# Layer-norm output on ScalarE, a statistics step behind the next maximum, and a two-tensor clamp in an attention loop

## The chip, the cores and the metric

One core of a Trainium2 chip runs one launch of the kernel. The metric is the device time of the launch in microseconds (us). Each engine has its own instruction stream and they meet only at semaphores: PE is TensorE (PEld its weight loads), DVE is VectorE, ACT is ScalarE, POOL is GpSimd, SP is SyncE, which here only issues DMAs.

## What is computed

A decoder layer in float32 on x of shape (16, 128, 256): 16 batch elements of 128 tokens. Each batch element is one **block** b of one 128-partition tile.

```python
x = layernorm(x + attention(x))                # the stage that is changed
x = layernorm(x + long_convolution(ctx, x))    # 16 heads, each a step of the second stage
x = layernorm(x + mixture_of_experts(x))       # third stage
# attention: 16 heads of 16; keys and values outside the 32 kept tokens are masked to zero
scores = einsum('bqhd,bkhd->bhqk', q, k) * scale
out = einsum('bhqk,bkhd->bqhd', softmax(scores), v) @ Wo + bo
# layernorm: (x - mean) / sqrt(var + 1e-5)
```

Masked keys have score 0, so the softmax maximum is at least 0: the kernel takes the negated maximum of the 32 kept scores per head and clamps it with min(., 0).

## The kernel before

The attention stage runs one step for each block, software pipelined. In step b the engines work on different blocks; all buffers named with j are double, the others single.

- PE, in this order: `scores(b+2)` (L599, needs the key tile `kbd` of that block and the queries), `weigh(b+1)` (L615, probabilities times values), `project(b)` (L630, needs `attnT` from ACT), `turn_x1(b-2)` (L638, transposes x1 into `p_x`; it waits for `x1_ready` and for `x1q_ready >= b-2`, since `p_x` is single), `turn_scores(b+2)` (L609), `turn_attn(b+1)` (L622).
- DVE: `chase(b+2)` is the row maximum (L933, `mx`), the clamp (L936, `negm`) and the shifted scores (L940); `normalise(b+1)` is L949, L952 and L954 (`attn`); `layer1(b)` adds the residual (L963, `res`), takes `bn_stats` (L965, `stats`), writes the normalised x1 of block b-1 (`x1_out`, L978, `x1r`), and aggregates the statistics of block b (`bn_aggr`, L970, `mv`).
- ACT: `attn_out(b)` (L1311, `attnT`), `queries_out(b+3)` (L1296), `x1q_copy(b-3)` (L1315, two copies out of `p_x`), `zero_share(b+2)` (L1301), `exps(b+2)` (L1307).
- POOL: it waits for `s_done >= b+2` and `res_ready >= b`; then `norm(b-1)` (L1488 `vare` = var + eps; L1490 `rstd` = that to the power -0.5), which waits for `mv_ready >= b`; then `blocks(b+3)` (L1474, the key tile `kbd` for the scores of block b+3) and `residual(b+1)` (L1483, `xbo`).
- SP: stores x1 of each block to memory (`x1d`); `x1_out(b)` waits until the store of block b-2 has landed.

Steps 0 to 2 and 13 to 15 are written out, the ten between run in a hardware loop of two steps per pass. Early in the stage POOL also issues two large DMAs that write zeros over the routing buffer `xsd` (L1509).

After step 15 comes the junction with the second stage. POOL, in steps 14 and 15, runs `norm(13)`, `residual(15)`, `multiply(0,0)` (L1522), `norm(14)`, `multiply(0,1)`, `norm(15)`. PE runs `turn_x1(14)`, the convolution `convolve(0,0)` (L674 to L676), `turn_x1(15)`, `convolve(0,1)`. ACT ends with:

```python
            steps(a, step, first=3, last=3)
            a.wait_ge(x1T_done, B - 2)
            x1q_copy(B - 3)
            for b in (B - 2, B - 1):
                a.wait_ge(x1T_done, b + 1)
                x1q_copy(b)
```

DVE starts the second stage (`products`, L1007) when all 16 `x1q_copy` are done. From there each head is `multiply` on POOL, `convolve` on PE, `products` on DVE, a wrap on ACT, and `turn_back` (L693) on PE. `load_head(2)` on SP, which brings the operands of head 2, waits for `conv_done >= 2`, so for `convolve(0,1)`.

Of the kernel before, what the change touches and what calls it, by code (L numbers as in the profile page):

```python
# [8 lines left out]
ALU = mybir.AluOpType  # L9
ACT = mybir.ActivationFunctionType  # L10
AX = mybir.AxisListType

P = 128
B, S, D = 16, 128, 256
C = D // P
NH, HD = 16, 16
# [26 lines left out]
C_ID, C_TRI, C_IOTA, C_HM, C_ONES, C_N = 0, 128, 256, 288, 296, 424  # L43
# [12 lines left out]
def decoder_layer(nc, x, constb, xT, ctxd, ker, skip, Wq, Wk, Wv, Wo, cols, rows, consts, gate, w13, w2, sw13, sw2, out):  # L56
    with ExitStack() as ctx:
        def sb(name, shape, dt=F32):
            return ctx.enter_context(nc.sbuf_tensor(name, shape, dt))
# [4 lines left out]
        def sem(name):  # L64
            return ctx.enter_context(nc.semaphore(name))


        cst = sb("cst", [P, C_W])
# [16 lines left out]
        chosenT = sb("chosenT", [B, P])  # L85
        chosen = sb("chosen", [P, B])
        place = sb("place", [P, B])
        half = sb("half", [P, 2])


        xbo = [sb(f"xbo{j}", [P, D]) for j in range(2)]
# [14 lines left out]
        mv = [sb(f"mv{j}", [P, 2]) for j in range(2)]  # L106
        vare = sb("vare", [P, 1])
        rstd = [sb(f"rstd{j}", [P, 1]) for j in range(2)]


        x1r = [sb(f"x1r{j}", [P, D]) for j in range(2)]
# [188 lines left out]
        mv_ready = sem("mv_ready")  # L300
        pool = sem("pool")
        rstd_ready = sem("rstd_ready")
        x1_ready = sem("x1_ready")
        out_sem = sem("out_sem")
        x1T_done = sem("x1T_done")
# [77 lines left out]
        def steps(eng, step, n=B, first=2, last=2, ways=2):  # L383

            for b in range(first):
                step(b, b % ways)
            assert (n - first - last) % ways == 0
            with eng.Fori(0, (n - first - last) // ways) as i:
                for k in range(ways):
                    step(i * ways + (first + k), (first + k) % ways)  # L390
            for b in range(n - last, n):
                step(b, b % ways)
# [18 lines left out]
        def known(b):  # L411
            return isinstance(b, int)
# [462 lines left out]
        def _(v):  # L875
# [11 lines left out]
            for r in range(4):  # L887
                v.memset(vbd[32 * r:32 * r + 32, :, :, r, HD:HD + 1], 1.0)
            v.memset(half[:, 0:1], EPS)
            v.memset(half[:, 1:2], -0.5).then_inc(setup, 1)  # L890
            v.wait_ge(cst_in, 48)
            v.tensor_scalar(bqs[:, :], colb[:, 0:C], SCALE, None, ALU.mult).then_inc(setup, 1)
# [32 lines left out]
            last.then_inc(val_out, 1)  # L925


            def chase(b, j):

                v.wait_ge(s_done, b + 1)  # L930
                if not (known(b) and b < 1):
                    v.wait_ge(negm_ready, b)
                v.tensor_reduce(mx[:, :], p_s[:, :].rearrange("p (h k) -> p h k", k=KEEP), AX.X, ALU.max,  # L933
                                negate=True).then_inc(mx_ready, 1)
                v.wait_ge(mx_ready, b + 1)
                v.tensor_scalar(negm[j][:, :], mx[:, :], 0.0, None, ALU.min).then_inc(negm_ready, 1)  # L936
                v.wait_ge(negm_ready, b + 1)
                if not (known(b) and b < 1):
                    v.wait_ge(t_done, b)
                v.tensor_tensor(shifted[:, :].rearrange("p (h k) -> p h k", k=KEEP),  # L940
                                p_s[:, :].rearrange("p (h k) -> p h k", k=KEEP),
                                negm[j][:, :].rearrange("p (h o) -> p h o", o=1).to_broadcast([P, NH, KEEP]),
                                ALU.add).then_inc(shifted_ready, 1)
# [14 lines left out]
            def layer1(b, j):  # L958
                v.wait_ge(xbo_ready, b + 1)
                v.wait_ge(y_done, b + 1)  # L960
                if not (known(b) and b < 2):
                    v.wait_ge(x1_ready, b - 1)
                v.tensor_tensor(res[j][:, :], p_proj, xbo[j][:, :], ALU.add).then_inc(res_ready, 1)  # L963
                v.wait_ge(res_ready, b + 1)
                v.bn_stats(stats[:, :], res[j][:, :]).then_inc(stats_ready, 1)  # L965
                v.wait_ge(stats_ready, b + 1)

                if not (known(b) and b == 0):
                    x1_out(b - 1, 1 - j)
                v.bn_aggr(mv[j][:, :], stats[:, :]).then_inc(mv_ready, 1)  # L970

            def x1_out(b, j):
                v.wait_ge(rstd_ready, b + 1)
                if not (known(b) and b < 2):

                    v.wait_ge(x1_stored[j], (b - j) * 8)
                    v.wait_ge(x1T_done, b - 1)
                v.tensor_scalar(x1r[j][:, :], res[j][:, :], mv[j][:, 0:1], rstd[j][:, 0:1], ALU.subtract,  # L978
                                ALU.mult).then_inc(x1_ready, 1)

            chase(0, 0)
            chase(1, 1)
# [2 lines left out]
            def step(b, j):  # L985
                if not known(b) or b + 2 < B:
                    chase(b + 2, j)
                if not known(b) or b + 1 < B:
                    normalise(b + 1, 1 - j)
                layer1(b, j)  # L990
            steps(v, step, first=3, last=3)
            x1_out(B - 1, 1)

            def window(ap, n):

# [256 lines left out]
        def _(a):  # L1252
# [41 lines left out]
            def queries_out(b, j):  # L1294

                a.copy(qT[j][:, :, :], qall[:, :, b * S:(b + 1) * S] if known(b) else qall[:, :, bass.ds(b * S, S)]  # L1296
                       ).then_inc(q_out, 1)
# [5 lines left out]
            def exps(b, j):  # L1303
                a.wait_ge(t_done, b + 1)
                if not (known(b) and b < 1):
                    a.wait_ge(o_done, b)
                a.activation(probs[:, :, :], p_t[:, :, :], ACT.Exp).then_inc(p_ready, 1)  # L1307
# [5 lines left out]
            def x1q_copy(b):  # L1313
                for lo, n in ((0, HEAD), (HEAD, WRAP - HEAD)):
                    last = a.copy(x1q[:, :, :, lo:lo + n, one(b)].rearrange("p h c i o -> p c h (i o)"),  # L1315
                                  p_x[:, :, :].rearrange("p c (h i) -> p c h i", i=HEAD)[:, :, :, 0:n])
                last.then_inc(x1q_ready, 1)
            queries_out(0, 0)
            queries_out(1, 1)
            zero_share(0, 0)  # L1320
# [5 lines left out]
            def step(b, j):  # L1326
                def has(d):
                    return not known(b) or b + d < B
                if not (known(b) and b < 3):
                    a.wait_ge(x1T_done, b - 2)  # L1330
                attn_out(b, j)
                if has(3):
                    queries_out(b + 3, 1 - j)
                if not (known(b) and b < 3):
                    x1q_copy(b - 3)
                if has(2):
                    zero_share(b + 2, j)
                    exps(b + 2, j)
            steps(a, step, first=3, last=3)
            a.wait_ge(x1T_done, B - 2)  # L1340
            x1q_copy(B - 3)
            for b in (B - 2, B - 1):
# [112 lines left out]
        def _(g):  # L1455
# [30 lines left out]
            def norm(b, j):  # L1486
                g.wait_ge(mv_ready, b + 1)
                g.tensor_tensor(vare[:, :], mv[j][:, 1:2], half[:, 0:1], ALU.add).then_inc(pool, 1)  # L1488
                g.wait_ge(pool, b + 1)
                g.tensor_tensor(rstd[j][:, :], vare[:, :], half[:, 1:2], ALU.pow).then_inc(rstd_ready, 1)  # L1490

            for q in range(4):
                g.wait_ge(xall_in[q], 16)
# [204 lines left out]
```

## Time and profile before

| | us |
|---|---|
| three timed runs | 453.89, 454.05, 456.14 (median 454.05) |
| profiled execution, its own time | 458.5 |
| its span in the trace | 456.8 |
| attention stage (first scores to last x1 transposed) | about 51.9 to 133.8 |
| second stage, 16 heads | about 134 to 224 |
| busy: PE 85%, DVE 61%, POOL 51%, ACT 35% | |

The span is what the rows below are placed in; the launch's own time lies 1.7 us above it. Shares of busy time are means over stages with different limits, so the rows below are read by stage. In the timeline, a row gives start, duration, engine, line, operation, tiles, and in brackets the idle time before it and what released it.

### The profile page before, as it was taken

What the parts mean: (1) busy time and instruction counts of PE and PEld (TensorE: products, weight loads), DVE (VectorE), ACT (ScalarE), POOL (GpSimd) and SP (SyncE); (2) the same over time, 40 slices, a digit from 0 to 9 for tenths busy, and PEclk for the clock granted to TensorE, in tenths of its full rate; (3) what the DMA queues carried; (4) which work ended last, traced back from release to release, by engine and by line L of the source; (5) the groups of instructions that cost most, each with busy time, mean ns of one, the idle gap of its engine ahead of it and who ended that gap; (6) DMA issues with size and microseconds to landing.
All of it is one profiled execution on the core that took longest, in us unless ns stands there. A gap on an engine that the chain in (4) does not pass through costs nothing.

```text
span 456.8 us, 8425 instructions
## 1 busy us (share of the span) xinstructions
PE 388.2 (85%) x2062; PEld 277.4 (61%) x2063; DVE 278.4 (61%) x796; ACT 157.7 (35%) x469; POOL 233.7 (51%) x414
## 2 busy tenths in 40 slices
PE   2699698798979999999778999569989999999671
PEld 1275386577747888888645777356657666666320
DVE  6710469688966877777649744226656666665081
ACT  0312524445431111111316444225445544454043
POOL 2201335455487988887111677704454545455182
PEclk9989879999999999999988999969999999999996
DMA  8930099410025555655174544222333333332492
GB/s 259 326 92 1 0 256 243 92 34 27 30 79 149 154 161 160 163 158 152 52 193 121 144 136 132 102 58 81 117 94 104 106 113 102 106 103 82 152 337 99
DMA packets 41667, 57.90 MB, mean 127 GB/s; under 512 B 5312, under 2 KB 35168, under 8 KB 41648
## 3 DMA queue, kind: packets, MB, share of 16 engines
q1 hardware_dynamic: 32384, 31.34, 24.1%
q0 software_dynamic: 7600, 23.19, 17.8%
q10 hardware_dynamic: 1664, 3.15, 1.9%
q8 instruction: 9, 0.15, 0.1%
q14 instruction: 10, 0.08, 0.1%
HBM read 31.00 MB, written 22.92 MB: 118 GB/s over the span
## 4 chain that ended last, share of the span: by engine, by line
PE 58%; DVE 11%; DMA 10%; POOL 7%; issue 7%; SPq 2%; ACT 2%; DVEq 0%; ACTq 0%; POOLq 0%
PE p_t L824 10%; POOL xsd L1603 7%; PE p_o L693 6%; PE p_kv L803 5%; PE p_qs L803 4%; DMA x1d<-x1r 3%; PE p_qs L813 2%; PE p_x L796 2%; PE p_qs L599 2%; PE p_kv L674 2%; DMA xall<-in_x_dram 2%; DVE mx L933 2%; PE p_qs L675 2%; PE p_qs L676 2%; PE p_qs L674 2%
## 5 line engine op out<-in xcount | busy, mean ns | idle before, releaser
L1522 POOL TENSOR_TENSOR room<-ctxr 128x320 f32<-128x320 f32 x64 | 51.8, 830 | 9.1 <-DMA toe<-kerd 5.0
L1621 POOL DMA_INDIRECT ypd<-room,idr x47 | 45.8, 974 | 17.7 <-issue 14.0
L824 PE MATMUL p_t<-roomy,room 88*128 x188 | 52.2, 400 | 1.2 <-ACT room L1430 0.5
L824 PEld LDWEIGHTS p_t<-roomy,room 88*128 88x128 f32 x188 | 32.1, 189 | 15.8 <-issue 12.9
L1202 DVE TENSOR_TENSOR rest<-p_x,w13room 128x256 f32<-128x256 f32 x47 | 19.9, 424 | 30.2 <-ACT w13room L1418 30.2
L1603 POOL DMA_INDIRECT xsd<-xall,pos x32 | 31.8, 994 | 10.0 <-issue 8.6
L1612 POOL TENSOR_TENSOR share<-room,cst 128x1 f32<-128x1 f32 x47 | 8.7, 185 | 50.8 <-DVE room L1198 36.6
L1474 POOL TENSOR_TENSOR kbd<-shared_room,cst 128x512 f32<-128x512 f32 x16 | 16.7, 1048 | 32.1 <-ACT shared_room L1283 22.2
L719 PE MATMUL p_kv<-sw13s,w13room 128*128 128x352 bf16 x96 | 30.6, 330 | 0.0
L719 PE MATMUL p_qs<-sw13s,w13room 128*128 128x352 bf16 x96 | 30.5, 328 | 0.0
L1430 ACT COPY room<-p_qs 88x256 f32<-88x256 f32 x47 | 17.3, 367 | 36.6 <-PE p_qs L813 36.6
L1360 ACT COPY x2T<-p_x 128x256 f32<-128x256 f32 x16 | 6.0, 372 | 65.9 <-PE p_x L702 65.9
L796 PE MATMUL p_x<-cst,room 128*128 128x128 f32 x94 | 18.7, 281 | 9.2 <-DMA room<-xsd 9.2
L803 PE MATMUL p_kv<-w13room 128*128 x144 | 26.0, 318 | 0.0
L1198 DVE TENSOR_SCALAR room<-p_t,share 128x256 f32<-128x256 f32 x47 | 22.7, 483 | 5.2 <-PE p_t L824 2.6
L758 PE MATMUL p_t<-sw2s,shT 128*128 128x256 f32 (+1 forms) x96 | 24.7, 395 | 0.0
L803 PE MATMUL p_qs<-w13room 128*128 x138 | 24.3, 313 | 0.0
L1488 POOL TENSOR_TENSOR vare<-mv,half 128x1 f32<-128x1 f32 x16 | 3.0, 189 | 36.0 <-DVE mv L970 33.6
L599 PE MATMUL p_qs<-kbd,qT 128*128 128x256 f32 x64 | 18.9, 421 | 2.9 <-ACT qT L1296 1.9
L813 PE MATMUL p_qs<-cst,room 128*88 128x128 f32 x94 | 18.3, 275 | 3.5 <-issue 3.5
L1418 ACT CAST w13room<-p_x 128x256 bf16<-128x256 f32 x47 | 17.5, 371 | 9.5 <-PE p_x L796 9.5
L1207 DVE TENSOR_TENSOR w13room<-rest,w13room 128x256 bf16<-128x256 f32 x47 | 20.0, 425 | 0.5 <-ACT w13room L1422 0.5
(247 smaller groups left out, 945.8 us busy)
## 6 DMA issues: line engine op xcount, KB each, us to landing
room<-xsd SPq DMA_DIRECT2D x47, 129.0 KB, 2.1
w13room<-ypd SPq DMA_DIRECT2D x16, 256.0 KB, 6.0
xsd<-room POOLq DMA_DIRECT2D x1, 3096.0 KB, 17.4
ctxr<-in_ctx_dram SPq DMA_DIRECT2D x16, 192.0 KB, 2.4
xsd<-room POOLq DMA_DIRECT2D x1, 2967.0 KB, 30.5
w13room<-in_w_dram POOLq DMA_DIRECT2D x16, 176.0 KB, 3.3
roomy<-in_w_dram POOLq DMA_DIRECT2D x8, 352.0 KB, 4.3
w13room<-in_xT_dram ACTq DMA_DIRECT2D x4, 512.0 KB, 5.5
```

The costliest lines, as they stand in the source:

```text
L599: last = pe.matmul(p_s[:, c * 256:(c + 1) * 256], qT[j][:, c, :], kbd[j][:, c, :, :], start=True, stop=True)
L693: last = pe.matmul(p_back[:, c * P:(c + 1) * P], shares(prod[j], c, s), ident, start=(s == 0), stop=(s == DIAG + TURNS - 1), is_transpose= ...
L719: last = pe.matmul(p, xp[j][:, q, c, :], sw13s[:, c, k * SI:(k + 1) * SI], start=(q == 0 and c == 0), stop=(q == 2 and c == C - 1))
L758: last = pe.matmul(p_z, shT[0:n, k, :], sw2s[0:n, k, :], start=(k == 0), stop=(k == 2))
L796: last = pe.transpose(p_xs[:, c, :], xs[j][:, c * P:(c + 1) * P], ident)
L803: last = pe.matmul(p_ab[j], xp[j][:, q, c, :], w13s[:, c, bass.ds(e, 1), :].rearrange("p o n -> p (o n)"), start=(q == 0 and c == 0), stop ...
L813: last = pe.transpose(p_hid[:, k, :], hid[j][:, k * KI:(k + 1) * KI], ident)
L824: last = pe.matmul(p_ye, hidT[j][:, k, :], w2s[:, bass.ds(e, 1), k, :].rearrange("p o n -> p (o n)"), start=(k == 0), stop=(k == 1))
L1198: v.tensor_scalar(ys[j][:, :], p_ye, share[k][:, 0:1], None, ALU.mult).then_inc(ys_ready, 1)
L1522: last = g.tensor_tensor(kv[f][:, c, :, :, :], a0, a1, ALU.mult)
L1603: g.indirect_dma_start(xsd, bass.IndirectOffsetOnAxis(pos[:, n:n + 1], 0), x2all[:, b, :], None).then_inc(scattered[k], 16)
L1621: g.indirect_dma_start(ypd, bass.IndirectOffsetOnAxis(idr[k][:, 0:1], 0), ys[k % 2][:, :], None).then_inc(ys_stored[k % 2], 16)
```

## The change

Three edits. `x1_out` moves from DVE to ACT as an Identity activation with scale `rstd` and bias `shift1` = -mean * rstd; it stands at the end of ACT's step b for block b-1, and the one of block 15 stands right behind the last step, so ahead of `x1q_copy(13)`. POOL's `norm` gets two more operations to make that bias. `bn_aggr` of block b-1 moves out of `layer1` and into `chase(b+2)`, between the maximum and the clamp. The clamp is a `tensor_tensor` minimum with a column of `cst` that holds 0, broadcast over the heads, in place of a `tensor_scalar`.

```diff
 # vector
+            def spread(b, j):
+                v.bn_aggr(mv[j][:, :], stats[:, :]).then_inc(mv_ready, 1)
             def chase(b, j):
+                if not (known(b) and b < 3):
+                    v.wait_ge(stats_ready, b - 2)
                 v.wait_ge(s_done, b + 1)
...
                                 negate=True).then_inc(mx_ready, 1)
+                if not (known(b) and b < 3):
+                    spread(b - 3, 1 - j)
                 v.wait_ge(mx_ready, b + 1)
-                v.tensor_scalar(negm[j][:, :], mx[:, :], 0.0, None, ALU.min).then_inc(negm_ready, 1)
+                v.tensor_tensor(negm[j][:, :], mx[:, :], cst[:, C_N:C_N + 1].to_broadcast([P, NH]), ALU.min
+                                ).then_inc(negm_ready, 1)
...
                 v.wait_ge(res_ready, b + 1)
+                if not (known(b) and b < 1):
+                    v.wait_ge(mv_ready, b)
                 v.bn_stats(stats[:, :], res[j][:, :]).then_inc(stats_ready, 1)
-                v.wait_ge(stats_ready, b + 1)
-                if not (known(b) and b == 0):
-                    x1_out(b - 1, 1 - j)
-                v.bn_aggr(mv[j][:, :], stats[:, :]).then_inc(mv_ready, 1)
-            def x1_out(b, j):
-                v.wait_ge(rstd_ready, b + 1)
-                if not (known(b) and b < 2):
-                    v.wait_ge(x1_stored[j], (b - j) * 8)
-                    v.wait_ge(x1T_done, b - 1)
-                v.tensor_scalar(x1r[j][:, :], res[j][:, :], mv[j][:, 0:1], rstd[j][:, 0:1], ALU.subtract,
-                                ALU.mult).then_inc(x1_ready, 1)
...
                 if not known(b) or b + 2 < B:
                     chase(b + 2, j)
+                else:
+                    v.wait_ge(stats_ready, b)
+                    spread(b - 1, 1 - j)
...
-            x1_out(B - 1, 1)
+            v.wait_ge(stats_ready, B)
+            spread(B - 1, 1)
 # scalar
+            def x1_out(b, j):
+                a.wait_ge(shift1_ready, b + 1)
+                if not (known(b) and b < 2):
+                    a.wait_ge(x1_stored[j], (b - j) * 8)
+                    a.wait_ge(x1T_done, b - 1)
+                a.activation(x1r[j][:, :], res[j][:, :], ACT.Identity, bias=shift1[j][:, 0:1], scale=rstd[j][:, 0:1]
+                             ).then_inc(x1_ready, 1)
...
                     exps(b + 2, j)
+                if not (known(b) and b < 1):
+                    x1_out(b - 1, 1 - j)
             steps(a, step, first=3, last=3)
+            x1_out(B - 1, 1)
             a.wait_ge(x1T_done, B - 2)
             x1q_copy(B - 3)
 # gpsimd
             def norm(b, j):
                 g.wait_ge(mv_ready, b + 1)
                 g.tensor_tensor(vare[:, :], mv[j][:, 1:2], half[:, 0:1], ALU.add).then_inc(pool, 1)
+                if not (known(b) and b < 1):
+                    g.wait_ge(shift1_ready, b)
+                g.tensor_tensor(negmean[:, :], mv[j][:, 0:1], half[:, 2:3], ALU.mult).then_inc(negmean_ready, 1)
                 g.wait_ge(pool, b + 1)
                 g.tensor_tensor(rstd[j][:, :], vare[:, :], half[:, 1:2], ALU.pow).then_inc(rstd_ready, 1)
+                g.wait_ge(negmean_ready, b + 1)
+                g.wait_ge(rstd_ready, b + 1)
+                g.tensor_tensor(shift1[j][:, :], negmean[:, :], rstd[j][:, :], ALU.mult).then_inc(shift1_ready, 1)
```

One `memset` at the start fills the column of -1 that `negmean` needs.

## Rows read from the trace of the kernel before

**Rows 1.** Windows: busy us of each engine (instructions), PEclk, DMA share, GB/s; second stage.

```profile
160.00:222.00 62.00, 61.38 (x376) 50.72 (x375) 47.45 (x143) 8.85 (x44) 47.51 (x72) 1.00 0.54 150
```

**Rows 2.** Timeline of one pass of the loop, two steps, chosen rows.

```profile
103.67 1.13 PE L599 MATMUL p_qs<-kbd,qT 128*128 128x256 f32 x4 [0.23 <-issue]
...
104.92 0.69 DVE L933 TENSOR_REDUCE mx<-p_qs 128x16 f32<-128x512 f32 x1 [0.65 <-PE p_qs L599]
105.21 1.05 POOL L1474 TENSOR_TENSOR kbd<-shared_room,cst 128x512 f32<-128x512 f32 x1
...
105.65 0.64 DVE L936 TENSOR_SCALAR negm<-mx 128x16 f32<-128x16 f32 x1
...
108.17 1.03 PE L599 MATMUL p_qs<-kbd,qT 128*128 128x256 f32 x4
...
109.27 0.18 DVE L970 BATCH_NORM_AGGREGATE mv<-stats 128x2 f32<-128x6 f32 x1
109.36 0.66 DVE L933 TENSOR_REDUCE mx<-p_qs 128x16 f32<-128x512 f32 x1
...
109.62 0.19 POOL L1488 TENSOR_TENSOR vare<-mv,half 128x1 f32<-128x1 f32 x1 [2.68 <-DVE mv L970]
...
109.89 0.55 POOL L1490 TENSOR_TENSOR rstd<-vare,half 128x1 f32<-128x1 f32 x1
110.06 0.17 DVE L936 TENSOR_SCALAR negm<-mx 128x16 f32<-128x16 f32 x1
...
110.40 1.05 POOL L1474 TENSOR_TENSOR kbd<-shared_room,cst 128x512 f32<-128x512 f32 x1
...
112.54 1.13 PE L599 MATMUL p_qs<-kbd,qT 128*128 128x256 f32 x4 [0.27 <-issue]
```

**Rows 3.** Timeline, the wait for x1's store and the scores behind it.

```profile
87.21 0.41 DVE L978 TENSOR_SCALAR x1r<-res,mv,rstd 128x256 f32<-128x256 f32 x1 [0.92 <-DMA x1d<-x1r]
...
90.52 1.03 PE L599 MATMUL p_qs<-kbd,qT 128*128 128x256 f32 x4
```

**Rows 4.** Groups by line with shapes, the operation on ACT nearest to the moved one.

```profile
L1451 ACT ACTIVATE xall<-shared_room,nm,rs 128x256 f32<-128x256 f32 x6 | 3.3, 593 | 1.3 <-POOL nm L1577 1.3
```

**Rows 5.** Timeline at the kernel's end, DVE beside POOL.

```profile
435.31 0.66 DVE L1237 TENSOR_TENSOR shared_room<-w13room,shared_room 128x512 f32<-128x512 f32 x1
435.49 0.56 POOL L1570 TENSOR_SCALAR nm<-mv 128x2 f32<-128x2 f32 x1 [0.31 <-DVE mv L1248]
```

**Rows 6.** Timeline from the last scores to the first products.

```profile
120.99 1.10 PE L599 MATMUL p_qs<-kbd,qT 128*128 128x256 f32 x4
...
127.59 1.62 POOL L1522 TENSOR_TENSOR room<-ctxr 128x320 f32<-128x320 f32 x2
...
131.40 0.44 PE L638 MATMUL p_x<-cst,x1r 128*128 128x128 f32 x2 [1.55 <-DVE x1r L978]
...
131.99 0.19 POOL L1488 TENSOR_TENSOR vare<-mv,half 128x1 f32<-128x1 f32 x1
...
133.83 0.81 ACT L1315 COPY roomy<-p_x 128x256 f32<-128x256 f32 x2 [1.15 <-PE p_x L638]
...
134.68 0.49 DVE L1007 TENSOR_TENSOR room<-p_kv,roomy 128x320 f32<-128x320 f32 x1 [1.43 <-ACT roomy L1315]
```

**Rows 7.** Timeline, head 2 on PE.

```profile
142.55 0.78 PE L674 MATMUL p_kv<-room,toe 128*128 128x320 f32 x2 [1.10 <-issue]
```

**Rows 8.** Idle PE (timeline), and the clock granted behind it (windows).

```profile
226.37 0.59 PE L711 MATMUL p_y<-gw,x2T 128*128 128x16 f32 x4 [2.61 <-DVE logit L1046]
...
227.00:228.00 1.00, 1.00 (x7) 0.56 (x6) 0.15 (x2) 0.00 (x0) 0.69 (x2) 0.72 0.09 25
228.00:229.00 1.00, 1.00 (x5) 0.55 (x4) 0.49 (x2) 0.00 (x0) 0.05 (x1) 0.50 0.39 130
...
230.00:231.00 1.00, 0.54 (x4) 0.20 (x2) 0.52 (x1) 0.75 (x2) 0.79 (x2) 0.58 0.32 110
...
443.05 1.98 PE L866 MATMUL p_x<-w13room,cst 128*128 128x512 f32 x4 [2.24 <-DMA w13room<-ypd]
```

More of the change, by code:

```diff
@@ L87, in decoder_layer @@
         place = sb("place", [P, B])
-        half = sb("half", [P, 2])
+        half = sb("half", [P, 3])
         xbo = [sb(f"xbo{j}", [P, D]) for j in range(2)]
@@ L108, in decoder_layer @@
         rstd = [sb(f"rstd{j}", [P, 1]) for j in range(2)]
+        negmean = sb("negmean", [P, 1])
+        shift1 = [sb(f"shift1{j}", [P, 1]) for j in range(2)]
         x1r = [sb(f"x1r{j}", [P, D]) for j in range(2)]
@@ L302, in decoder_layer @@
         rstd_ready = sem("rstd_ready")
+        negmean_ready = sem("negmean_ready")
+        shift1_ready = sem("shift1_ready")
         x1_ready = sem("x1_ready")
@@ L889, in _ @@
             v.memset(half[:, 0:1], EPS)
+            v.memset(half[:, 2:3], -1.0)
             v.memset(half[:, 1:2], -0.5).then_inc(setup, 1)
```

## The prediction, made before the changed kernel was run

> **What bounds the kernel now.** I read the windows by stage first, then the timeline of one loop pass, then the waits on stores, then the junction with the second stage. From 142.55 us on PE has no gaps: in the second stage it is busy 61.38 of 62.00 us [rows 1]. So whatever the attention stage and the junction gain or lose up to that row arrives in the total, and nothing of it is absorbed later.
>
> In the attention loop a pass of two steps takes 112.54 - 103.67 = 8.87 us, 4.43 a step [rows 2]. The cycle that sets it runs between PE and DVE: scores of a block, maximum, clamp, shifted scores, normalising of the block before, its transposition, next scores. POOL's key tile is ready well ahead: it starts at 105.21, ends at 106.26, and its scores start at 108.17. What lengthens one of the two steps is the clamp: 0.64 us where it meets the key tile on POOL, 0.17 us where it does not; the long one ends at 106.29, with the key tile [rows 2].
>
> **Clamp.** In the loop 0.47 us in one step of two could be saved. The clamp becomes a two-input operation of the same size; nearest price 0.17 us, its own unheld row. The trace shows such an operation (both inputs in SBUF) colliding too: L1237 runs from 435.31 to 435.97 and POOL's L1570, issued 0.18 us after it, lasts until 436.05, 0.56 us [rows 5]. The Trainium skill's page "SBUF — State Buffer", section "Who interferes with whom", says the same for both directions: a VectorE instruction with two SBUF inputs contends with a GpSimd instruction that reads SBUF. By it the new form alone would save nothing where key tile and clamp still meet. Whether they meet is decided by the next edit, so both prices stay in the range: 0 and 0.47 us in a step.
>
> **Statistics step behind the next maximum.** The aggregation lasts 0.18 us, and a following independent instruction starts 0.09 us after it [rows 2]: instructions without a wait between them overlap by about 0.08. Behind a maximum of 0.69 it starts 0.61 after that one's start, and the clamp had to wait for the maximum's end (0.70 after its start) anyway, so on DVE it costs 0 to 0.1. The cost is at POOL: norm(b-1) waits for this aggregation, and the key tile of block b+3 is queued behind norm(b-1). What is late next is thus the scores of block b+3. Cycle through POOL, from rows 2: scores to maximum 1.25 (104.92 - 103.67); maximum to aggregation 0.61; aggregation to `vare` 0.35 (109.62 - 109.27); `vare` to key tile before 0.78 (110.40 - 109.62). New in that stretch are `negmean` and `shift1`, each priced as `vare` at 0.19, 0.15 by overlap. `vare` to `rstd` takes 0.30 in place of 0.27; `shift1` waits for `rstd`'s end, 0.55 + 0.08; then 0.15 to the key tile: 1.08. Key tile 1.05, hand-over to PE 0.05. Sum 1.25 + 0.61 + 0.35 + 1.08 + 1.05 + 0.05 = 4.39 us, every step. The PE-DVE cycle would fall to about 4.2 (8.87 less 0.47, halved), so the POOL cycle sets the pace: 4.39 against 4.43. The clamp now ends before `vare` starts (maximum + 0.9 against + 0.96), so it is not held; its gain is real, and is eaten by the later key tile.
>
> Seven steps lie between the scores at 90.52 and the last at 120.99: 30.47 before [rows 3, 6], 7 x 4.39 = 30.7 after, **+0.3**. Bounds for the POOL sum: 4.25 (the small operations hide) to 4.6 (each new wait on POOL adds its 0.08, and contention the rest), -0.7 to +1.7 over seven steps.
>
> **x1 on ACT.** DVE loses 0.41 us a step [rows 3], mostly time in which it waits for the scores anyway (0.65 idle at 104.92) [rows 2]: 0. ACT gains 0.59 each [rows 4], about 0.50 to the next instruction. It stands between `exps` and `attn_out`; attnT is half a microsecond later but `project` is reached only after `scores` and `weigh` on PE, over 1 us later. ACT is 35% busy. Identity and Exp already follow each other on ACT before the loop (L1283, L1301) with no table load between them. Cost in the loop 0. The stores: x1_out waits for a store twice under the zeroing DMAs, the second time until 87.21 [rows 3]. Now ACT stands there, and queued behind it are attn_out and with it `project`, instead of DVE's maximum. From release to the next-but-one scores it was 90.52 - 87.21 = 3.31; now x1_out, attnT, project, the transpositions come to about 3, and the POOL cycle allows little more: **-0.2**; if the earlier stores also land earlier, up to -1.0, if not 0.
>
> **The junction.** Here the move costs. x1_out(15) is now in front of x1q_copy(13) in ACT's queue. turn_x1(14) on PE waits for x1q_copy(13), since p_x is single; behind turn_x1(14) in PE's queue stand convolve(0,0), turn_x1(15) and convolve(0,1); the first products wait for x1q_copy(15). In the old order x1q_copy(13) waited only for PE. Counted from the last scores S = 120.99 [rows 6], old: turn_x1(14) at S+10.41, norm(15) at S+11.00, products at S+13.69. New, on POOL: multiply(0,0) about where it was (S+6.6: the aggregation no longer stands behind x1r, -0.33; two more small operations, +0.30), +1.62, norm(14) 1.08, multiply(0,1) 1.62, less overlap: norm(15) at about S+10.85. Then `shift1` 0.93 later, 0.19 long: x1_out(15) from S+12.0 to S+12.6, x1q_copy(13) 0.81 [rows 6], turn_x1(14) at S+13.35. That is **+2.95** for turn_x1(14) and all behind it. The path to head 2 had 1.10 us of slack on PE (idle before 142.55) [rows 7], while head 2's load, behind convolve(0,1), moves by about 1.6: from head 2 on **+1.85**. Bounds 1.2 (POOL earlier by 0.6) and 2.5.
>
> **PE's clock.** PE will be idle between turn_x1(13), which ends at about S+8.9, and S+13.35: 4.4 us. After an idle of 2.61 us the granted clock fell from 1.0 to 0.5 (from 2.4 to 1.2 GHz) at about 227.6 and rose again at about 230.8, with PE busy most of the time between [rows 8]. After 2.24 us (before 443.05) the trace shows no fall. An idle of 4.4 us is longer than either. If the clock is down for 3.3 us of work, as there, 1.6 us are lost; if it is down until all the work on the path is through (turn_x1(14), convolve(0,0), turn_x1(15), convolve(0,1), about 4 us at full speed), up to 4. The row is the nearer: **+1.9**, or 0 if the clock stays.
>
> **Sum.** +0.3 - 0.2 + 1.85 + 1.9 = +3.85. Against the profiled execution: its own time 458.5 (span 456.8) becomes 462.3 (460.6). The median of the timed runs, 454.05, lies 4.4 below the profiled execution; the difference is put on it: **457.8 us**. The `memset` at the start lies under the input loads: 0.
>
> **Rivals.**
> 1. The clock stays up through the gap. For: the 2.24 us idle without a fall. Against: the gap is twice as long. +1.95: 456.0.
> 2. The POOL cycle is slower than counted: 4.6 a step instead of 4.39, as the register-valued waits of `negmean` and `shift1` are not free. For: three waits more on one queue. Against: `vare` to `rstd`, with a wait of that kind, took 0.27 for 0.19 of work. With 7 steps +1.5: 459.3.
> 3. Other side, faster: the key tile is not late and the loop runs at the PE-DVE cycle, 4.2 a step, 7 x 4.2 = 29.4, -1.1; ahead of the stores two held clamps are free, -0.9, and the stores land earlier, -0.5; and ACT reaches x1q_copy(13) no later than before. It decides where the POOL stretch (1.08 + 1.05) is shorter by 0.2 a step. For: DVE is relieved of 0.41 us a step and POOL is 51% busy. Against: the order of the queues, which no duration changes. -2.5 and neither junction nor clock cost: 451.5. With the junction's cost kept, it is no change.
>
> **Chances.** Forecast 0.58; rival 1 0.20; rival 2 0.14; rival 3 0.08. About 0.5%, 2.3 us, is what a measurement of this kernel can tell from no change: 451.8 to 456.3. Slower: the forecast and rival 2, 0.68, after 0.04 of the forecast's lower end falls within 0.5%. Same: rival 1 and that end, 0.24. Faster: 0.08. Range: from the low end of the loop (-0.7), stores at -0.5 and rival 1 at its low end of +1.2, that is 454.1, to 460.1 (rival 2 with most of the junction's and the clock's upper ends, +0.65 and +0.3). The likeliest case's own range is 456.3 to 459.3.
>
> **What the profile after would show.** Right: every clamp in the loop near 0.17 and none at 0.6; `vare` 0.95 after the maximum's start, key tile about 2.0 after it, PE idle before L599 with POOL's L1474 as releaser, pass of 8.8; x1_out on ACT at 0.5 to 0.6 and no table load; at the junction ACT idle before x1r of block 15 behind `shift1`, then three x1q copies in a row behind it, PE idle for over 4 us before L638, and a granted clock of 0.5 at the first convolutions; the second stage as long as before from head 2 on. Wrong: clamps still at 0.6 in the loop (then the key tile was not late); PE released by DVE or ACT before L599; `turn_x1` of block 14 no later after the last scores than 10.4; a clock of 1.0 in the first convolutions. Most likely to spoil the number is the clock: it is worth half of the forecast.

## The result and the profile after

The changed kernel takes 458.44 us (median of 10 runs, 457.18 to 459.38), the kernel before 455.55 us (10 runs beside them, 453.22 to 457.76). The ratio is 1.006, with a 95% interval of 1.0033 to 1.0088: **2.9 us slower**. The forecast was 457.8 us, slower with a chance of 0.68. Executions over 1.5% above the fastest of the same kernel are left out of every ratio here.

The profiled execution of the changed kernel took 459.2 us, its span is 457.2. That is only 0.4 above the span of before, so the two spans say little by themselves. They are cut into stretches at rows that both traces have. S8 is the start of the scores of block 8, S15 of the last scores, and "head 2" is the start of its first convolution.

| stretch, us | before | after | difference |
|---|---|---|---|
| start to scores of block 2 (same code) | 61.38 | 61.46 | +0.08 |
| block 2 to S8 (the two waits on stores) | 29.14 | 27.14 | -2.00 |
| S8 to S15 (seven steps of the loop) | 30.47 | 31.12 | +0.65 |
| S15 to head 2 (junction) | 21.56 | 25.59 | +4.03 |
| block 2 to head 2, sum | 81.17 | 83.85 | +2.68 |
| head 2 to the end (same code) | 314.25 | 311.89 | -2.36 |

The last stretch has no edit in it. Over the fourteen traces of this study it varies between 311.5 and 315.3 us, and the first one between 58.1 and 61.5. So a single span can't tell a change of 2.7 us, and the medians and the stretches in between have to. A small part lies outside the span: the launch's own time is 2.0 to 2.1 us above it in every execution of the changed kernel, and 1.7 us in the mean of those of before. So 0.3 of the 2.9 us is in no stretch, and no run shows what it is.

**Loop.** Timeline of one step after the change, POOL, DVE and the scores (answers to [rows 2]):

```profile
93.11 1.13 PE L603 MATMUL p_qs<-kbd,qT 128*128 128x256 f32 x4 [0.40 <-POOL kbd L1489]
...
94.36 0.69 DVE L943 TENSOR_REDUCE mx<-p_qs 128x16 f32<-128x512 f32 x1 [1.36 <-PE p_qs L603]
...
94.97 0.17 DVE L934 BATCH_NORM_AGGREGATE mv<-stats 128x2 f32<-128x6 f32 x1
95.08 0.17 DVE L948 TENSOR_TENSOR negm<-mx,cst 128x16 f32<-128x16 f32 x1
95.29 0.19 POOL L1503 TENSOR_TENSOR vare<-mv,half 128x1 f32<-128x1 f32 x1 [1.72 <-DVE mv L934]
...
95.57 0.55 POOL L1508 TENSOR_TENSOR rstd<-vare,half 128x1 f32<-128x1 f32 x1
...
96.26 0.19 POOL L1511 TENSOR_TENSOR shift<-negmean,rstd 128x1 f32<-128x1 f32 x1
...
96.40 1.05 POOL L1489 TENSOR_TENSOR kbd<-shared_room,cst 128x512 f32<-128x512 f32 x1
...
97.51 1.13 PE L603 MATMUL p_qs<-kbd,qT 128*128 128x256 f32 x4 [0.20 <-POOL kbd L1489]
...
102.01 1.13 PE L603 MATMUL p_qs<-kbd,qT 128*128 128x256 f32 x4 [0.40 <-POOL kbd L1489]
```

The reader follows one circle: scores, maximum, statistics, four small operations on POOL, key tile, next scores 0.06 us behind its end. The releaser of the scores is now POOL's key tile; before, that tile lay finished for 1.91 us when its scores began (106.26 to 108.17 in [rows 2]). The clamp takes 0.17 or 0.18 us in every step of the loop and is over, at 95.25, before POOL's `vare` starts at 95.29. A pass of two steps takes 8.90 us, against 8.78 and 8.87 in the two passes of before that were compared.

**Stores.** Timeline around the two waits on stores of x1, first before, where [rows 3] has the second wait only:

```profile
79.47 1.03 PE L599 MATMUL p_qs<-kbd,qT 128*128 128x256 f32 x4
82.67 0.41 DVE L978 TENSOR_SCALAR x1r<-res,mv,rstd 128x256 f32<-128x256 f32 x1 [2.74 <-DMA x1d<-x1r]
...
86.25 1.12 PE L599 MATMUL p_qs<-kbd,qT 128*128 128x256 f32 x4 [0.26 <-issue]
```

Then after the change (answers to [rows 3]):

```profile
79.40 1.13 PE L603 MATMUL p_qs<-kbd,qT 128*128 128x256 f32 x4 [0.22 <-POOL kbd L1489]
79.48 0.60 ACT L1328 ACTIVATE x1r<-res,shift,rstd 128x256 f32<-128x256 f32 x1 [0.20 <-DMA x1d<-x1r]
...
84.20 1.12 PE L603 MATMUL p_qs<-kbd,qT 128*128 128x256 f32 x4 [0.69 <-POOL kbd L1489]
85.39 0.60 ACT L1328 ACTIVATE x1r<-res,shift,rstd 128x256 f32<-128x256 f32 x1 [1.82 <-DMA x1d<-x1r]
...
86.39 1.12 PE L634 MATMUL p_qs<-roomy,attnT 128*128 128x256 f32 x4 [0.23 <-ACT attnT L1316]
...
88.60 1.13 PE L603 MATMUL p_qs<-kbd,qT 128*128 128x256 f32 x4 [0.16 <-POOL kbd L1489]
```

The second wait holds ACT for 1.82 us and the next scores still come 4.40 us after the last (84.20 to 88.60), a step like any other. Right behind x1_out in ACT's queue stands `attn_out`, which PE needs late in its step; `zero_share` comes 0.7 us after the clamp (87.08 against 86.34) instead of 0.05, and the next scores don't wait for it. The first wait is where the stretch gets shorter: its step took 6.78 us before (79.47 to 86.25) and takes 4.80 now (79.40 to 84.20).

**Junction.** Timeline from the last scores to head 2 (answers to [rows 6, 7]):

```profile
119.72 1.13 PE L603 MATMUL p_qs<-kbd,qT 128*128 128x256 f32 x4 [0.31 <-POOL kbd L1489]
...
128.08 0.38 PE L642 MATMUL p_x<-cst,x1r 128*128 128x128 f32 x2
...
131.49 0.19 POOL L1511 TENSOR_TENSOR shift<-negmean,rstd 128x1 f32<-128x1 f32 x1
131.72 0.60 ACT L1328 ACTIVATE x1r<-res,shift,rstd 128x256 f32<-128x256 f32 x1 [2.08 <-POOL shift L1511]
132.22 0.78 ACT L1320 COPY roomy<-p_x 128x256 f32<-128x256 f32 x2
133.14 0.66 PE L642 MATMUL p_x<-cst,x1r 128*128 128x128 f32 x2 [4.68 <-ACT roomy L1320]
...
138.33 0.49 DVE L1012 TENSOR_TENSOR room<-p_kv,roomy 128x320 f32<-128x320 f32 x1 [8.89 <-ACT roomy L1320]
...
145.31 0.78 PE L678 MATMUL p_kv<-room,toe 128*128 128x320 f32 x2
```

Windows of the same stretch: length, then busy us and instructions of PE, PEld, DVE, ACT, POOL, the granted clock of PE, DMA share, GB/s.

```profile
131.00:132.00 1.00, 0.00 (x0) 0.00 (x0) 0.00 (x0) 0.28 (x1) 0.54 (x2) 0.94 0.00 0
132.00:133.00 1.00, 0.00 (x0) 0.00 (x0) 0.00 (x0) 1.00 (x3) 0.97 (x2) 0.50 0.00 0
...
137.00:138.00 1.00, 1.00 (x5) 0.80 (x4) 0.00 (x0) 0.52 (x2) 0.82 (x2) 0.50 0.00 0
138.00:139.00 1.00, 1.00 (x3) 0.64 (x3) 0.67 (x2) 0.30 (x2) 0.80 (x2) 0.65 0.03 8
```

PE stands idle for 4.68 us, with x1 of block 14 ready, because the copy that would free `p_x` is queued behind the normalising of block 15, which itself waits for POOL. In the last 1.3 us of the idle, at 131.9, the granted clock falls from 1.0 to 0.5, 2.4 to 1.2 GHz, and it is back only at 138.7, 6.8 us later. One pair of transpositions takes 0.66 us there and 0.38 at full clock.

### The profile page after: what moved, and what is told of

Its sections match the earlier page's. It is cut to its first block, busy times and chain, and to the rows that moved or that the text cites. A ratio compares the mean times of both kernels' runs of the same rounds, so it can differ in the third digit from the quotient of the medians.

```text
span 457.2 us, 8484 instructions
## 1 busy us (share of the span) xinstructions
PE 391.4 (86%) x2062; PEld 280.7 (61%) x2063; DVE 267.8 (59%) x781; ACT 164.3 (36%) x485; POOL 237.8 (52%) x446
## 4 chain that ended last, share of the span: by engine, by line
PE 60%; POOL 16%; DVE 7%; issue 6%; DMA 5%; ACT 2%; SPq 1%; POOLq 0%; ACTq 0%; DVEq 0%
PE p_t L828 11%; POOL xsd L1624 7%; PE p_o L697 6%; PE p_kv L807 5%; PE p_qs L807 5%; PE p_qs L603 4%; POOL kbd L1489 3%; PE p_qs L817 3%; DVE mx L943 2%; PE p_x L800 2%; PE p_kv L678 2%; DMA xall<-in_x_dram 2%; PE p_qs L680 2%; PE p_qs L679 2%; PE p_qs L678 2%
## 5 line engine op out<-in xcount | busy, mean ns | idle before, releaser
L943 DVE TENSOR_REDUCE mx<-p_qs 128x16 f32<-128x512 f32 x16 | 11.1, 691 | 24.0 <-PE p_qs L603 24.0
L762 PEld LDWEIGHTS p_t<-sw2s,shT 128*128 128x128 f32 (+1 forms) x96 | 18.9, 205 | 3.1 <-issue 0.3
```

What stands on the lines that cost most here:

```text
L762: last = pe.matmul(p_z, shT[0:n, k, :], sw2s[0:n, k, :], start=(k == 0), stop=(k == 2))
```

## The experiments

Twelve kernels ran, in three groups of four; those of a group ran on one chip beside the kernel before, whose median over all executions was 455.63, 456.65 and 455.28 us. In the table "trace" is the stretch from block 2 to head 2 less the 81.17 us of before, and "timed" is the ratio and what it makes on 455.5 us.

| kernel | group | S8 to S15 | S15 to head 2 | trace, us | timed ratio [95%] | timed, us |
|---|---|---|---|---|---|---|
| e1_copy_first | 1 | 31.15 | 22.43 | -0.4 | 0.9981 [0.9956, 1.0005] | -0.9 |
| e2_pe_filler | 1 | 31.15 | 23.36 | +0.5 | 0.9993 [0.9965, 1.0021] | -0.3 |
| e3_key_first | 1 | 28.79 | 25.19 | -0.1 | 0.9998 [0.9961, 1.0035] | -0.1 |
| e4_both | 1 | 28.79 | 21.79 | -4.3 | 0.9879 [0.9848, 0.9910] | -5.5 |
| e5_clamp_alone | 2 | 31.09 | 21.59 | +2.8 | 0.9997 [0.9958, 1.0036] | -0.1 |
| e6_spread_back | 2 | 31.32 | 25.36 | +3.9 | 1.0120 [1.0047, 1.0193] | +5.5 |
| e7_norm_first | 2 | 29.50 | 20.93 | -2.3 | 0.9992 [0.9956, 1.0029] | -0.4 |
| e8_spread_alone | 2 | 29.30 | 21.14 | -2.5 | 1.0000 [0.9968, 1.0032] | 0.0 |
| c9_after_again | 3 | 31.09 | 24.74 | +2.1 | 1.0088 [1.0054, 1.0122] | +4.0 |
| c10_both_again | 3 | 28.81 | 22.21 | -3.3 | 0.9964 [0.9921, 1.0006] | -1.6 |
| c11_norm_first_again | 3 | 28.77 | 20.93 | -4.4 | 0.9969 [0.9929, 1.0009] | -1.4 |
| c12_clamp_back | 3 | 31.04 | 26.13 | +3.4 | 1.0108 [1.0049, 1.0166] | +4.9 |

The traces of e5, e6 and e7 hold something that the others don't: PE's clock fell already in a wait on a store, for 6.8 us in e5 and 3.4 us in e6 and e7. In e7 it fell 0.9 us behind an idle of 2.53 us:

```profile
87.03 1.27 PE L634 MATMUL p_qs<-roomy,attnT 128*128 128x256 f32 x4 [2.53 <-ACT attnT L1318]
...
89.80 1.77 PE L603 MATMUL p_qs<-kbd,qT 128*128 128x256 f32 x4
```

It makes S8 to S15 too long in these three rows, since the step behind S8 took 4.93, 5.28 and 4.99 us there, against 4.25 to 4.52 in the other traces. The traced execution of e5 took 460.43 us, the longest of its twelve, and its +2.8 isn't used.

Trace and timing differ by an offset that goes with the group: timed less trace is -1.2 to 0.0 in group 1, +1.6 to +2.5 in group 2 (without e5), +1.5 to +3.0 in group 3. There is one profile of before for all groups, and its sum stands for another chip's. Inside a group the offset varies by 1.2, 0.9 and 1.4 us. Some pairs agree closely: c10 against c9 is -5.4 by the trace and -5.6 timed, e4 against e1 -3.9 and -4.6, c12 against c9 +1.3 and +0.9. So kernels are compared inside a group where that can be, and with before by the ratio. The means of all executions that the ratios use put e1, e2 and e4 at 1.0005, 1.0019 and 0.9906 of before, 0.0024 to 0.0027 above the ratios of the table; in groups 2 and 3, and for e3, the two agree within 0.0015. About 1 us of what e1, e2 and e4 gain in the last column thus hangs on how the executions are averaged.

### e1_copy_first: the order of ACT's queue at the junction

The changed kernel with one call moved:

```diff
             steps(a, step, first=3, last=3)
-            x1_out(B - 1, 1)
             a.wait_ge(x1T_done, B - 2)
             x1q_copy(B - 3)
+            x1_out(B - 1, 1)
```

> The changed kernel with one line moved on ACT: x1q_copy(13) ahead of x1_out(15). Theory A (the order at the junction plus the clock behind its gap cost about 4 us up to head 2): turn_x1 of block 14 starts about 9.9 us after the last scores (13.4 in the changed kernel), PE has no gap over 2 us there, the granted clock stays 1.0, products start near +13.9 (18.6), head 2 near +21.6 (25.6): 4 us less than the changed kernel, about 0.998 of the kernel before. Rival B (the junction's wait is hidden by POOL's multiply and head 2's loads anyway): head 2 moves by under 1 us, the total stays at 1.006.

Head 2 comes at S15 + 22.43 instead of + 25.59: 3.16 us of the junction hang on the place of this one call; the same move gives 3.40 from e3 to e4 and 2.53 from c9 to c10. But two details were missed. `turn_x1(14)` came at S15 + 10.75, not + 9.9. And the clock fell all the same. Timeline and windows:

```profile
130.51 0.41 PE L642 MATMUL p_x<-cst,x1r 128*128 128x128 f32 x2 [2.01 <-ACT roomy L1320]
```

```profile
132.00:133.00 1.00, 1.00 (x3) 0.31 (x1) 0.00 (x0) 1.00 (x3) 0.92 (x2) 0.51 0.00 0
...
134.00:135.00 1.00, 1.00 (x3) 0.62 (x2) 0.26 (x1) 0.71 (x2) 1.00 (x2) 0.50 0.81 262
```

The copy of block 13 still stands behind x1_out of block 14 in step 15, and that one waits for POOL; so PE idles for 2.01 us, and the clock falls 1.5 us after the end of that idle, with PE busy again. It is down for 3.4 us, half as long as after. Head 2 is 0.8 us later than the 21.6 expected, and both misses are in it; how much each has wasn't taken apart.

### e2_pe_filler: the clock alone

The changed kernel plus ten matmuls whose result nobody uses, on PE, just before `turn_x1(14)`:

```diff
+            for _ in range(10):
+                pe.matmul(p_8[:, 0:256], ident, cst[:, 0:256], start=True, stop=True)
```

> The changed kernel with ten matmuls into an unused PSUM bank on PE between turn_x1(13) and turn_x1(14), some 4.3 us of work in a gap of 4.7; their results are not read. It parts the clock from the wait. Theory A: turn_x1 of block 14 stays at +13.4 after the last scores, the granted clock stays 1.0 in the convolutions, products near +16.7 in place of 18.6, the total 1.9 us under the changed kernel. Rival C (the clock's fall costs nothing that counts, since head 2 waits for loads): the total stays at the changed kernel's.

```profile
126.60 4.48 PE L669 MATMUL p<-cst 128*128 128x256 f32 x20
...
131.46 0.41 PE L642 MATMUL p_x<-cst,x1r 128*128 128x128 f32 x2 [0.38 <-ACT roomy L1322]
...
134.76 0.49 DVE L1014 TENSOR_TENSOR room<-p_kv,roomy 128x320 f32<-128x320 f32 x1 [7.03 <-ACT roomy L1322]
```

```profile
132.00:134.00 2.00, 2.00 (x10) 1.40 (x10) 0.00 (x0) 0.80 (x3) 0.18 (x1) 1.00 0.66 202
```

`turn_x1(14)` comes at S15 + 13.44, as in the changed kernel (13.42): the order is untouched. From it to the first products it takes 3.30 us, against 5.19 after (133.14 to 138.33) and 3.28 before [rows 6]. Head 2 comes at 23.36 against 25.59. So the junction's 4.03 us split into 2.23 for the clock and 1.80 for the order (23.36 - 21.56). Work that does nothing makes the kernel faster: 0.9993 of before, where the changed kernel is at 1.006 and 1.0088.

### e3_key_first: POOL's queue in the loop

The changed kernel, with the key tile ahead of the statistics work:

```diff
+                if b + 3 < B: blocks(b + 3, 1 - j)
                 g.wait_ge(res_ready, b)
                 norm(b - 1, 1 - j)
-                if b + 3 < B: blocks(b + 3, 1 - j)
```

> The changed kernel with POOL's key tile for block b+3 issued ahead of norm(b-1) instead of behind it. Theory A (the loop's pace is set by maximum, statistics, norm, key tile, scores): PE waits no more for the key tile, a pass of two steps falls from 8.9 to about 8.5, clamps stay at 0.17, last scores 1.4 us earlier counted from the store wait, total 1.4 us under the changed kernel, the junction unchanged. Rival D (PE and DVE set the pace anyway): pass stays at 8.8 to 8.9, total unchanged.

```profile
92.89 1.13 PE L603 MATMUL p_qs<-kbd,qT 128*128 128x256 f32 x4 [0.28 <-issue]
...
95.07 0.19 POOL L1503 TENSOR_TENSOR vare<-mv,half 128x1 f32<-128x1 f32 x1 [1.71 <-DVE mv L934]
...
96.92 1.03 PE L603 MATMUL p_qs<-kbd,qT 128*128 128x256 f32 x4
...
100.62 1.04 POOL L1489 TENSOR_TENSOR kbd<-shared_room,cst 128x512 f32<-128x512 f32 x1
101.16 1.12 PE L603 MATMUL p_qs<-kbd,qT 128*128 128x256 f32 x4 [0.23 <-issue]
```

The scores are no longer released by POOL (their key tile was long finished, and that of the next ones is under way while they start), and a pass takes 8.27 to 8.30 us instead of 8.90; the seven steps take 28.79 instead of 31.12. The loop of the changed kernel is held by the queue order on POOL. What is left, 4.14 a step, is the PE-DVE cycle, which the prediction put at about 4.2. More was gained than expected: 2.33 us over the seven steps instead of 1.4, and a pass of 8.3 instead of 8.5. Timed, e3 is at 0.9998 of before, the changed kernel at 1.006 and 1.0088.

### e4_both and c10_both_again: both moves

The edits of e1 and e3 together.

> Both moves, on ACT at the junction and on POOL in the loop. Theory A: the gains add, 5.4 us under the changed kernel, about 0.994 to 0.996 of the kernel before. If they do not add, what one gives back is hidden by the other, and the time lies at the better of the two.

> The kernel with both moves again, since the first run of it has few timed executions and lies lower (0.988) than its parts add up to. Theory A: junction 3.8 us and loop 2.3 us under the changed kernel, about 6, ratio 0.993 to 0.996 if the first was lucky in the store's landing, 0.988 again if not.

Loop 28.79 and 28.81, junction 21.79 and 22.21: the two moves add up. Against the changed kernel of the same group c10 is 1.2% faster. Against before it is 0.9964, with 1 just inside the interval; the first measurement, from four runs only, had 0.9879. The larger number isn't relied on.

### e5_clamp_alone and c12_clamp_back: the form of the clamp

e5 is the kernel before with the new clamp alone; c12 the changed kernel with the old one.

```diff
-                v.tensor_scalar(negm[j][:, :], mx[:, :], 0.0, None, ALU.min).then_inc(negm_ready, 1)
+                v.tensor_tensor(negm[j][:, :], mx[:, :], cst[:, C_N:C_N + 1].to_broadcast([P, NH]), ALU.min
+                                ).then_inc(negm_ready, 1)
```

> The kernel before with the clamp alone as an operation on two tensors. Theory A (two inputs in SBUF are held by POOL's key tile as the old form was): the clamps of the long steps stay at 0.6 us, the pass of two steps stays at 8.8 to 8.9, ratio 0.998 to 1.002. Rival E (the two-tensor form is not held): all clamps at 0.17, 0.47 us less a pass and 0.8 less ahead of the stores, 2 to 3 us in all, ratio 0.994 to 0.996.

> The changed kernel with the clamp as tensor_scalar again. Theory A (in the changed order no key tile meets a clamp, and before the loop either form is held): nothing moves, clamps of the loop 0.17, total as the changed kernel's. Rival E (the two-tensor form is what freed the clamps): clamps at 0.6 in one step of two, total 1 to 3 us longer.

e5, timeline of the loop:

```profile
106.01 1.05 POOL L1475 TENSOR_TENSOR kbd<-shared_room,cst 128x512 f32<-128x512 f32 x1
106.44 0.64 DVE L936 TENSOR_TENSOR negm<-mx,cst 128x16 f32<-128x16 f32 x1
```

The new form is held by the key tile exactly as the old one, 0.61 to 0.64 us in every second step, and ends with it; the pass stays at 8.83 to 8.87 and the ratio is 0.9997. In c12 the old form takes 0.17 us in every step of the loop. The form decides nothing; where the clamp stands against the key tile decides. c12 differs from c9 by less than their intervals. The prediction cited the Trainium skill, page "SBUF — State Buffer", section "Who interferes with whom", for a VectorE instruction with two SBUF inputs that contends with a GpSimd instruction that reads SBUF. The trace of e5 agrees with it, with 0.61 to 0.64 us for such a clamp.

### e6_spread_back and e8_spread_alone: the statistics step

e6 is the changed kernel with the aggregation back behind `bn_stats` (and one 128x1 operation of no use between them); e8 is the kernel before with the aggregation alone moved behind the next maximum, x1 still on DVE and no further operation in `norm`. e6's edit:

```diff
                 if not (known(b) and b < 3):
-                    spread(b - 3, 1 - j)
...
+                v.wait_ge(stats_ready, b + 1)
+                v.tensor_scalar(pad[:, :], half[:, 0:1], 1.0, None, ALU.mult)
+                spread(b, j)
```

> The changed kernel with bn_aggr back right behind bn_stats in layer1 (and a 128x1 multiply of no use between them), so that norm and key tile come as early as in the kernel before; x1 on ACT, the clamp and the junction are as changed. Theory A: PE no more waits for the key tile; the key tile meets clamps again, which are held up to 0.6 us, and the pass lies at 8.4 to 8.8 in place of 8.9; the junction costs as in the changed kernel. Rival D (the statistics' place doesn't matter): pass 8.9, PE still released by the key tile.

> The kernel before with the statistics step behind the next maximum alone; x1 stays on DVE, the clamp stays as it was. Theory A: the key tile comes behind the clamp, so all clamps of the loop fall to 0.17 and meet nothing, and the key tile (without the two small operations: 0.3 shorter) gives a cycle of 4.1, so PE and DVE set the pace at about 4.2, a pass of 8.4: 1 to 2 us under the kernel before, the junction as before. Rival: the pass stays at 8.8, since the later key tile takes what the clamp gives.

e6, then e8:

```profile
105.38 1.05 POOL L1484 TENSOR_TENSOR kbd<-shared_room,cst 128x512 f32<-128x512 f32 x1
105.74 0.71 DVE L945 TENSOR_TENSOR negm<-mx,cst 128x16 f32<-128x16 f32 x1
```

```profile
100.02 0.19 POOL L1500 TENSOR_TENSOR vare<-mv,half 128x1 f32<-128x1 f32 x1 [1.50 <-DVE mv L929]
...
100.80 1.05 POOL L1486 TENSOR_TENSOR kbd<-shared_room,cst 128x512 f32<-128x512 f32 x1
...
102.29 1.12 PE L599 MATMUL p_qs<-kbd,qT 128*128 128x256 f32 x4 [0.28 <-issue]
```

In e6 key tile and clamp meet again in every second step (0.66 to 0.71 us) and the pass of 8.76 to 8.84 is hardly below 8.90: the step's late place costs the key tile, but its early place costs the clamp. In e8 the clamps are all at 0.17 and the key tile, 0.78 behind `vare` instead of 1.11, is still out of the way of the scores: pass 8.41 to 8.46, seven steps 29.30. Between e8 and the changed kernel lie the two new operations of `norm`, x1 on ACT and the form of the clamp. The 0.33 us that the two add in front of the key tile (1.11 - 0.78) would make 2.3 over seven steps, but part of the circle is slack in e8, and 1.8 is what the loops differ by. Of the two edits that ran alone, this one shortens the loop and the clamp's form doesn't; x1 on ACT was never run alone. In timed runs e8 is 1.0000 of before, within 0.3%; that the trace's gain isn't seen there stays open (see below).

### e7_norm_first and c11_norm_first_again: the rest of the junction

e4 with POOL's `norm(15)` ahead of `multiply(0,1)`, and four matmuls without use before `turn_x1(14)`:

```diff
-                if known(b) and b >= B - 2:
+                if known(b) and b == B - 2:
...
-                    multiply(0, b - (B - 2), 0)
+                    multiply(0, 0, 0)
...
+            multiply(0, 1, 0)
```

> Both moves of the run before, plus POOL's norm(15) ahead of multiply(0,1), plus four matmuls of no use on PE ahead of turn_x1(14) in place of its 1.9 us gap. Theory A: x1_out(15) about 1 us earlier, the granted clock stays 1.0 there, products near +13.8 after the last scores in place of 14.9, head 2 near +20.8 in place of 21.8: 1 us under the run with both moves, ratio 0.985 to 0.987. Rival: nothing to be had below it, ratio 0.988.

> The kernel with norm(15) ahead of multiply(0,1) and the four matmuls again: head 2 at 20.9 after the last scores, 0.9 us under the run with both moves beside it, if the difference between the first two measurements was the stores' landing and not the edit.

c11, timeline, then windows (its last scores start at 113.96):

```profile
123.73 0.19 POOL L1505 TENSOR_TENSOR vare<-mv,half 128x1 f32<-128x1 f32 x1 [0.53 <-DVE mv L936]
...
124.67 0.41 PE L642 MATMUL p_x<-cst,x1r 128*128 128x128 f32 x2 [0.27 <-ACT roomy L1322]
...
127.99 0.49 DVE L1014 TENSOR_TENSOR room<-p_kv,roomy 128x320 f32<-128x320 f32 x1 [4.33 <-ACT roomy L1322]
```

```profile
123.00:128.00 5.00, 4.73 (x21) 3.28 (x20) 0.62 (x3) 3.42 (x8) 4.29 (x10) 1.00 0.18 58
```

Products at S15 + 14.03 and head 2 at S15 + 20.93 in both runs, 0.2 and 0.1 off what was expected, with the clock at 1.00 throughout. That junction is shorter than before's (21.56). Timed, it can't be told from c10: 0.9969 and 0.9964, where 0.9 us less had been expected. e7 came out at 0.9992 where 0.985 to 0.987 had been expected; that forecast was built on e4's 0.9879.

### c9_after_again: the changed kernel again

> The changed kernel itself, for a comparison on one chip with the three beside it: 1.003 to 1.009 of the kernel before.

Loop 31.09, junction 24.74, ratio 1.0088 [1.0054, 1.0122]. The loop repeats to 0.03 us, the junction only to 0.9: with c12 (26.13, same code there) it spans 24.7 to 26.1. To `turn_x1(14)` the three are alike (13.42, 13.43, 13.42); to the first products they are 18.61, 18.12 and 18.61. In c9 the clock was down for 3.4 us only, in after and c12 for 6.8, and `convolve(0,1)` is through at S15 + 18.84 instead of 20.02 and 19.98. What c12 has above after comes later, from the load of head 2, which went out at the same place (20.49 and 20.45):

```profile
143.59 3.19 POOL L1543 TENSOR_TENSOR room<-ctxr 128x320 f32<-128x320 f32 x4 [1.40 <-DMA toe<-kerd]
```

```profile
142.68 3.19 POOL L1542 TENSOR_TENSOR room<-ctxr 128x320 f32<-128x320 f32 x4 [1.97 <-DMA toe<-kerd]
```

That is after, then c12: 3.38 and 3.96 us from issue of the load (140.21 and 138.72). So the clock's price in the junction, against e2, is 1.38 us in c9 and 2.23 in after; the two are the same kernel, so its code doesn't decide which of them an execution gets.

## Why the prediction was right, step by step

The forecast of slower, by 3.75 us (457.8 less 454.05), met a measured 2.9 (and 4.0 in the third group). Its sum was +3.85 us and the trace gives +2.68 between block 2 and head 2. Term by term:

- **Loop, +0.3: measured +0.65.** The circle through POOL is as worked out: 1.25, 0.61, 0.32, 1.11, 1.05, 0.06 us make 4.40 against 4.39. Every second step takes 4.50 instead, with 1.20 to 1.21 us from `vare` to the key tile, as the wait of `shift1` for `rstd` took 0.23 or 0.24 us where 0.08 was counted. That is rival 2's mechanism at a tenth of a us every second step, not at 0.2 in each. That the order of the queue, and not a duration, decides was shown by e3.
- **Stores, -0.2: measured -2.00. This is the term that was mis-sized**, beyond its own bound of -1.0. The step counted only the chain behind the release, and took it from the second wait (87.21), whose step of 4.27 us had lost nothing; the time was lost at the first, which its rows don't have. It left out how late a release may come at no cost, and that the landing itself varies. In the step with the first wait the store was released 3.20 us after the scores before, and the step took 6.78, release plus 3.6. With x1_out on ACT the step is release plus 2.9, as counted (2.24, 2.48 and 3.32 us make 5.12 in c10, 5.40 in e4, 6.23 in e3), and it is 4.80 or 4.81 whatever the release for 0.08, 1.23 and 1.51 (after, e1, e2). With x1 on DVE, the first wait of e5 and both of e8 have release plus 3.4 to 3.6. So the move itself is worth about 0.6 us where the release is late. The exceptions are e6 and e7, with x1 on ACT and release plus 3.7 and 3.8: there the clock fell in the wait. The rest, some 1.4 us, is that the release came 3.1 us earlier in its step: 0.9 because the store was issued earlier (70.78 against 71.67), 2.3 because it landed sooner (8.7 us from issue against 11.0). The landing took 8.8 to 10.7 in the other kernels, by no order of their edits, and 8.7 to 10.1 in the five with the changed kernel's loop; so a part of the -2.00 is chance in the two traces. How large a mean over runs would be isn't shown: e5, which is before but for the clamp's form, has 31.33 us for this stretch in an execution that was long anyway, before has 29.14. The five traces with the changed kernel's loop (after, e1, e2, c9, c12) all have 27.1 to 27.5 us for the stretch.
- **Junction, +1.85: measured +1.80** (e2 less before), and `turn_x1(14)` at S15 + 13.42 against 13.35. e1 shows that the place of one call makes it.
- **Clock, +1.9: measured +2.23** (after less e2), and +1.38 in c9. Rival 1, that the clock stays, is ruled out by the granted clock, down for 6.8 us in after and 3.4 us in c9. The forecast took 3.3 us down and 1.6 us lost from [rows 8]; that the price came out near it is in part luck, as the same code also gets the shorter one.
- **DVE relieved by 0.41 us a step, counted as 0:** right. DVE's busy time fell from 278.4 to 267.8 us, and its wait before the maximum grew instead, from 0.65 to 1.36 us. ACT at 593 ns an operation, the price from [rows 4], with 164.3 us busy (36%), delays nothing in the loop.
- **Clamp, both prices left open:** the new form is worth 0 by itself (e5), and in the changed kernel 0.17 us is due to its place (c12).

Rival 3, faster, had its two gains in the trace (clamps free, stores earlier), but its condition, a POOL stretch that is short enough, holds only in e8 and in the kernels with the key tile first (e3, e4, e7, c10, c11).

The error of the sum is thus +1.8 from the stores, less 0.35 of the loop and 0.3 of the clock. The time came out near all the same, which is luck, since the median of before was 1.5 us higher beside this kernel than in the runs shown, 455.55 against 454.05.

**Open.** The timed runs of groups 2 and 3 come out 1.5 to 3 us less favourable than the traces do to every variant but e5, those of group 1 don't. A late store in the one profile of before would make its sum too large, which fits groups 2 and 3 but not group 1; before would have to be profiled in each group. 0.3 us of it is the part outside the span, 2.0 to 2.1 us instead of 1.7 in every kernel but e5, e6 and e8. So whether e8 beats before isn't settled. Why a store lands after 8.7 us or 11 under the zeroing DMAs wasn't tried, nor was a smaller amount of filler in c11. The best versions are c10 and c11. By the medians of the executions that the ratios use, 454.08 and 453.57 us, they are 4.8 and 5.3 us below the changed kernel of their group (458.86) and 0.6 and 1.1 us below before (454.71); that they beat before isn't shown, since both ratios have 1 inside their interval, and only e4's four executions speak clearly for it.

## What to carry to other kernels

When an operation is moved to an idle engine, the price isn't its duration but the queue it joins: list what stands behind it there, and at the ends of a loop, where written-out calls meet, look whether it now waits for something late in front of something that was ready. A dependent small operation placed in front of a large one that feeds the critical engine turns an idle engine into the bound; put the large one first. Where a wait moves to an engine with slack, work out how late the release may come at no cost, not only how fast the chain behind it runs.

## What the runs showed of the hardware

- In the loop a VectorE operation of 128x16 was held until POOL's 128x512 key tile ended, 0.59 to 0.71 us against 0.17, in the form with a constant and in the form with two tensors alike.
- The granted clock was halved behind an idle of PE of 4.68 us, and, with PE already busy again, behind one of 2.01 us (e1) and one of 2.53 us (e7), though 2.24 us had shown no fall [rows 8]. So the length of the last idle alone doesn't decide, and the runs don't show what else does. The same code had the clock down for 6.8 us (after, c12) or 3.4 us (c9) behind the same idle of 4.68 us, at a cost of 2.23 us in after and 1.38 us in c9.
- Twenty matmul instructions without use, 4.48 us of PE's time in an idle stretch, left the clock at 1.00, and head 2 came 2.23 us earlier than in after.
- Four dependent 128x1 operations on POOL take 1.11 to 1.21 us together, of which 1.12 is their own duration: what they overlap and what they wait about cancel.
- An Identity activation of 128x256 with scale and bias per partition takes 593 ns on ACT; the same work on DVE, a subtraction and a multiplication in one operation, took 0.41 us [rows 3].
